# A two-layer graph convolution: the last slot of every fifth chunk fetched row by row on two hardware queues

**Profile.** How to read it: one execution, slowest core, us unless ns; L and a number is a source line. 1 busy time by engine, 2 the same in 40 slices (tenths; PEclk the granted TensorE clock), 3 DMA queues, 4 the chain that set the end, 5 groups by cost and what they waited for, 6 DMA issues and landing times.

```text
span 2078.4 us, 25930 instructions
## 1 busy us (share of the span) xinstructions
PE 1737.5 (84%) x8740; PEld 664.1 (32%) x8740; DVE 778.3 (37%) x2411; ACT 316.9 (15%) x647; POOL 1506.7 (72%) x1596
## 2 busy tenths in 40 slices
PE   3459888888888888888888898888888888888888
PEld 3433333332223323223333333323333233332333
DVE  9944444444444444444442222212222122221221
ACT  7701111111111111111111111001110011100010
POOL 2277777777777777777777777777777777777775
PEclk9969999999999999999999999999999999999999
DMA  9898888888888888888878888888888888888886
GB/s 254 274 329 246 242 242 241 242 242 241 236 238 242 241 242 236 241 238 242 243 227 253 254 256 255 252 249 252 256 255 250 256 254 248 256 253 253 248 249 183
DMA packets 188713, 514.94 MB, mean 248 GB/s; under 512 B 45270, under 2 KB 46957, under 8 KB 187338
## 3 DMA queue, kind: packets, MB, share of 16 engines
q0 software_dynamic: 128576, 422.78, 69.3%
q1 hardware_dynamic: 56374, 90.16, 12.6%
q10 hardware_dynamic: 3638, 0.42, 0.3%
HBM read 472.40 MB, written 40.84 MB: 247 GB/s over the span
## 4 chain that ended last, share of the span: by engine, by line
POOL 68%; issue 23%; DVE 4%; PE 3%; DMA 2%; ACT 0%; SPq 0%; ACTq 0%; DVEq 0%
POOL arena L560 68%; PE ps L1356 2%; DVE w_all L844 1%; PE ps L1232 1%; DVE work L844 1%; DMA table<-factors 1%; DMA table<-arena 0%; DMA arena<-table,idx_all 0%; DVE stats L853 0%; DVE arena L862 0%; DMA src_i<-in_src_dram 0%; PE ps L1224 0%; ACT arena L689 0%; ACT arena L679 0%; PE ps L1364 0%
## 5 line engine op out<-in xcount | busy, mean ns | idle before, releaser
L560 POOL DMA_INDIRECT arena<-table,idx_all x1536 | 1453.9, 947 | 473.5 <-issue 467.3
L1356 PE MATMUL ps<-arena,hots 128*32 128x512 f32 x5048 | 726.1, 608 | 145.3 <-DVE hots L1023 83.4
L1356 PEld LDWEIGHTS ps<-arena,hots 128*32 128x32 f32 x5048 | 184.8, 110 | 660.6 <-issue 453.3
L1023 DVE TENSOR_SCALAR hots<-iota_f,loc_all,arena 128x64 f32<-128x64 f32 (+1 forms) x768 | 237.1, 333 | 372.7 <-DMA arena<-table,idx_all 371.6
L1232 PE MATMUL ps<-arena 128*128 128x512 f32 (+1 forms) x432 | 196.5, 597 | 35.8 <-ACT arena L689 35.8
L1232 PE MATMUL ps<-w_all,arena 128*128 128x512 f32 (+1 forms) x432 | 196.2, 597 | 35.8 <-ACT arena L689 35.8
L679 ACT ACTIVATE arena<-ps,scal 128x512 f32<-128x512 f32 x106 | 72.9, 687 | 926.5 <-PE ps L1420 885.1
L1232 PE MATMUL ps<-arena,work 128*128 128x512 f32 (+1 forms) x432 | 198.1, 602 | 0.0
L1232 PE MATMUL ps<-w_all,work 128*128 128x512 f32 (+1 forms) x432 | 192.4, 589 | 0.0
L1140 DVE SCALAR_TENSOR_TENSOR ps<-ps,scal,arena 128x512 f32<-128x512 f32 x52 | 39.5, 759 | 350.0 <-PE ps L1232 350.0
L1032 DVE TENSOR_SCALAR hots_next<-iota_f,loc_next 128x32 f32<-128x32 f32 x51 | 13.7, 269 | 393.8 <-PE ps L1420 393.8
(11 more groups left out here) (158 smaller groups left out, 725.3 us busy)
## 6 DMA issues: line engine op xcount, KB each, us to landing
arena<-table SPq DMA_DIRECT2D x106, 256.0 KB, 3.9
arena<-table,idx_all POOLq DMA_INDIRECT x1550, 4.1
table<-arena SPq DMA_DIRECT2D x53, 256.0 KB, 4.0
arena<-in_x_dram SPq DMA_DIRECT2D x53, 256.0 KB, 5.6
out_dram<-arena SPq DMA_DIRECT2D x53, 256.0 KB
table<-arena SPq DMA_DIRECT2D x10, 1124.4 KB
arena<-in_x_dram POOLq DMA_DIRECT2D x9, 1120.0 KB, 34.5
w_all<-in_L_gnn_W_dram SPq DMA_DIRECT2D x2, 1024.0 KB, 11.8
```

The lines of the kernel that those rows point to most:

```text
L560: nc.gpsimd.indirect_dma_start(out=rows_of(n, c)[0:rn, 0:RW if L == 0 else D], out_offset=None, in_=table[L][0:NEAR if near else N, :], in ...
L1023: hot = nc.vector.tensor_scalar(hot_of(n, c)[:, cols], iota_f[:, cols], loc, factor_of(i, c), ALU.is_equal, ALU.mult)
L1356: return nc.tensor.matmul(tx_ps[n % 2][strip, :], hot_of(n, c)[:, strip], rows_of(n, c)[:, 0:D], start=start, stop=stop)
```

**Old kernel.**

| | us |
|---|---|
| median of 3 runs | 2082.85 (2082.38 to 2084.41) |
| the profiled execution | 2080.23, its span 2078.4 |
| TensorE busy | 1737.5 (84%) |
| VectorE busy | 778.3 (37%) |
| ScalarE busy | 316.9 (15%) |
| GpSimd busy | 1506.7 (72%) |

**Computes.**

```python
h = relu(layernorm(x))
norm = -dinv[src] * dinv[dst]                 # dinv = rsqrt of the out-degree, 0 where it is 0
def conv(h, W0, W1, b):
    tx1 = segment_sum(h[src] * norm[:, None], dst, num_segments=6250)
    return h @ W0 + tx1 @ W1 + b
g = layer_norm(conv(h, W1_0, W1_1, b1), gamma, beta)
g = where(g >= 0, g, 0.01 * g)
out = x + conv(g, W2_0, W2_1, b2)
```

**Change tried.** The last slot of chunks 5, 10, ..., 50 of either layer (a "lone" slot, 20 in all) is no longer gathered by GpSimd. Its 128 rows are loaded one by one into a buffer of their own, `single_rows`, during the five chunks before it: in each, Sync issues 16 rows and then ScalarE's queue 10, until all 128 are covered. Each issue first reads the row's node from `idx_all` into a register. Each row is cut into 8 pieces (260 bytes in the first layer, 256 in the second). For that the rows of the first table grow from 514 to 520 columns (2,056 to 2,080 bytes), and with them every gathered row of the first layer. The one-hots and matmuls of a lone slot wait on a semaphore of that buffer.

```diff
--- before.py
+++ after.py
@@ -50,7 +50,9 @@
 
     TURN_AT = 18
 
-    RW = D + 2
+    RW = D + 8
+    FW = 2
+    PIECES = 8
 
 
     EP = 125
@@ -82,6 +84,9 @@
     LAST_STRIPS = ((0, 5), (1, 9), (5, 13), (9, SLOTS))
     LAST_BOUNDS = ((1, False, 1), (5, True, 1), (5, False, 2), (9, True, 2), (9, False, 3), (13, True, 3))
     SETS = 3
+    EVERY = 5
+    SP_ROWS, AC_ROWS = 16, 10
+    assert (SP_ROWS + AC_ROWS) * EVERY >= P
     NSC = 6
     HD = D // 2
 
@@ -127,6 +132,7 @@
         gen_rows = arena[0:EP, at_rooms + ROOMS * D:]
         assert at_own + 7 == ROOMS and at_rooms + ROOMS * D + RW >= NT * RW
 
+        single_rows = sb("single_rows", [P, RW])
         hots = sb("hots", [P, 2 * SLOTS * P])
         hots_next = sb("hots_next", [P, 2 * Q])
         w_all = sb("w_all", [P, 2 * KC * D])
@@ -149,7 +155,7 @@
         work = sb("work", [P, 5, D])
         node_vec = sb("node_vec", [TR, 11, NT])
         scal_all = sb("scal_all", [TR, NT, NSC])
-        factors = sb("factors", [TR, NT, RW - D])
+        factors = sb("factors", [TR, NT, FW])
         scal = sb("scal", [P, NC * NSC])
         ones = sb("ones", [P, 1])
         ones_row = sb("ones_row", [1, P])
@@ -257,6 +263,7 @@
         s_tab = sem("table0_out")
 
         s_gath = [[sem(f"slot_rows_in{u}_{c}") for c in range(SLOTS)] for u in range(SETS)]
+        s_single = [sem(f"single_rows_in{L}") for L in range(2)]
         s_pass, s_dpass, s_apass = sem("pool_passed"), sem("vector_passed"), sem("scalar_passed")
         s_hot, s_hotx, s_carry = sem("hot_ready"), sem("next_chunk_hot_ready"), sem("carry_ready")
         s_tx = sem("tx_in_psum")
@@ -297,10 +304,35 @@
         def first_slot(i):
             return i // 4 * GROUP + (SHORT + (i % 4 - 1) * SLOTS if i % 4 else 0)
 
+        lone_chunks = range(EVERY, NC - 2, EVERY)
+
+        def lone(i, c):
+
+            return i in lone_chunks and c == slots_of(i) - 1
+
         def landed(L, i, c):
 
             n = L * NC + i
-            return 16 * sum(c < slots_of(m % NC) for m in range(n % SETS, n + 1, SETS))
+            return 16 * sum(c < slots_of(m % NC) and not lone(m % NC, c) for m in range(n % SETS, n + 1, SETS))
+
+        def singles_in(i):
+
+            return 16 * P * (i // EVERY)
+
+        def single_parts(i):
+
+            share = SP_ROWS + AC_ROWS
+            at = i % EVERY * share
+            return range(at, min(at + SP_ROWS, P)), range(min(at + SP_ROWS, P), min(at + share, P))
+
+        def load_single(engine, L, i, p):
+
+            into = i // EVERY * EVERY + EVERY
+            slot = first_slot(into) + slots_of(into) - 1
+            node = engine.value_load(idx_all[p:p + 1, slot:slot + 1])
+            width = D if L else RW
+            engine.dma_start(single_rows[p:p + 1, 0:width], table[L][bass.ds(node, 1), 0:width],
+                             max_dma_last_dim=4 * width // PIECES).then_inc(s_single[L], 16)
 
         def hot_no(L, i, c):
 
@@ -320,7 +352,7 @@
             return scal[:, bass.ds(i * NSC + n, 1)]
 
         def rows_of(n, c):
-            return rows[n % SETS][:, c, :]
+            return single_rows[:, :] if lone(n % NC, c) else rows[n % SETS][:, c, :]
 
         def hot_of(n, c):
             at = (n % 2 * SLOTS + c) * P
@@ -380,7 +412,7 @@
             sp.wait_ge(s_factor, 1)
             with nc.allow_non_contiguous_dma(reason="the factor in each row of the table"):
                 for n0, n1 in ((ACT_ROWS, TA), (TA, TR)):
-                    sp.dma_start(table_rows[n0:n1, :, D:RW], factors[n0:n1, :, :]).then_inc(s_factor_out, 16)
+                    sp.dma_start(table_rows[n0:n1, :, D:D + FW], factors[n0:n1, :, :]).then_inc(s_factor_out, 16)
             sp.wait_ge(s_scales, 1)
             sp.dma_start(node_scales.rearrange("(p t) c -> p (t c)", t=NT),
                          scal_all[:, :, :].rearrange("p t c -> p (t c)")).then_inc(s_scal_out, 16)
@@ -466,6 +498,15 @@
                         sp.wait_ge(s_t2, i + 3)
                         sp.wait_ge(s_tab1, 16 * 5)
                         load_own(1, i - NC + 4)
+                    if i < lone_chunks[-1]:
+                        if L and i == 0:
+                            sp.wait_ge(s_tx, lone_chunks[-1] + 1)
+                        elif i == 0:
+                            sp.wait_ge(s_factor_out, 48)
+                        elif i % EVERY == 0:
+                            sp.wait_ge(s_tx, L * NC + i + 1)
+                        for p in single_parts(i)[0]:
+                            load_single(sp, L, i, p)
                     sp.wait_ge(s_ready, i + 3)
                     store_chunk(array, i, s)
                     if L == 1 and i <= NC - 3:
@@ -554,6 +595,8 @@
 
                         pool.wait_ge(s_tx, n - SETS + 1)
                     for c in range(slots_of(i)):
+                        if lone(i, c):
+                            continue
                         at = first_slot(i) + c
 
                         rn = REST if at == S - 1 else P
@@ -646,7 +689,7 @@
             act.wait_ge(s_tab, 2 * 16 * (NG - 1))
             act.wait_ge(s_factor, 1)
             with nc.allow_non_contiguous_dma(reason="the factor in each row of the table"):
-                act.dma_start(table[0].rearrange("(p t) n -> p t n", t=NT)[0:ACT_ROWS, :, D:RW],
+                act.dma_start(table[0].rearrange("(p t) n -> p t n", t=NT)[0:ACT_ROWS, :, D:D + FW],
                               factors[0:ACT_ROWS, :, :]).then_inc(s_factor_out, 16)
             act.wait_ge(s_locps, 1)
             nc.scalar.copy(loc_all[:, 0:4 * P], dst_ps[0][:, :]).then_inc(s_loccol, 1)
@@ -715,6 +758,13 @@
                     if i + 2 < NC:
                         copy_own(L, i + 2)
                     copy_txT(L, i)
+                    if i < lone_chunks[-1]:
+                        if L and i == 0:
+                            act.wait_ge(s_tab1, 16 * (NC + 1))
+                        elif i == 0:
+                            act.wait_ge(s_factor_out, 48)
+                        for p in single_parts(i)[1]:
+                            load_single(act, L, i, p)
                     if L == 0:
                         take_std(i)
                         make_sloped(i, i % 2)
@@ -1019,7 +1069,10 @@
                     hot = nc.vector.tensor_scalar(hot_of(n, c)[:, cols], iota_f[:, cols], loc, None, ALU.is_equal)
                 else:
 
-                    dve.wait_ge(s_gath[n % SETS][c], landed(L, i, c))
+                    if lone(i, c):
+                        dve.wait_ge(s_single[L], singles_in(i))
+                    else:
+                        dve.wait_ge(s_gath[n % SETS][c], landed(L, i, c))
                     hot = nc.vector.tensor_scalar(hot_of(n, c)[:, cols], iota_f[:, cols], loc, factor_of(i, c),
                                                   ALU.is_equal, ALU.mult)
                 hot.then_inc(s_hot, 1)
@@ -1347,7 +1400,9 @@
             def slot_ready(L, i, c):
 
                 pe.wait_ge(s_hot, hot_no(L, i, c))
-                if L:
+                if L and lone(i, c):
+                    pe.wait_ge(s_single[L], singles_in(i))
+                elif L:
                     pe.wait_ge(s_gath[(NC + i) % SETS][c], landed(L, i, c))
 
             def strip_sum(L, i, t, c, start, stop):
```

**Effect.** The kernel now needs 15.7% more time.

The changed kernel takes 2409.6 us (median of 8 runs, 2401.61 to 2419.19) against 2082.72 us: ratio 1.1569, 95% interval 1.1543 to 1.1596. It is 327 us slower.

What follows compares the result with a forecast made beforehand. GpSimd's gather issue, about 1.25 us a slot, was taken to set the pace. Moving 20 slots saves 25 us, less 5 us allowed for side costs: 2083 - 25 + 5 = 2063 us, range 2052 to 2125.

Steps and rivals of the forecast that it cites:

- What bounds the kernel before: GpSimd's issue of the gathers sets the pace: about 1.25 us a slot, 18.7 us a chunk of 15 slots.
- 25 us: Gain on GpSimd's queue: 20 slots taken off at 1.25 us each, all on the path.
- The cost of one row: Issue of a single row on Sync or ScalarE: taken as 0.8 us, between 0.52 and 1.11 us in the trace.
- ScalarE in the first layer: 8.0 us of issues between copy and square root, then 10.8 us: a loop of 18.8 us, at the limit.
- Sync in the second layer: Sync's chunk, no layer named: 12.8 us for 16 rows plus at most three old issues, 16.1 of 18.7 us.
- Rows that land a microsecond late: At the lone slot: the last rows may land about a microsecond late, within the 5 us allowance.
- The wider rows: Gathers of layer one: 1% more bytes, within the 5 us allowance.
- The way to the other side that it named: Rows at 1.11 us: Sync needs 21.1 us a chunk, 2.4 over pace in 100 chunks, about 2,320 us; slower overall 0.33.

**Why the prediction was wrong.**

- **What bounds the kernel before: right.** GpSimd's gathers, 1.25 us each, set its pace. With ten of them moved and the queues not full (every tenth chunk, 8 rows a chunk by Sync and 5 by ScalarE) the kernel took 2067.1 us against 2079.8, 12.7 us less, where 10 x 1.25 = 12.5 us stand. That 25 us were there to win with 20 gathers fits this, but no run shows it.
- **The cost of one row: mis-sized, and this decided the outcome.** The prediction took 0.8 us a row, between an issue with the node at hand (0.52 us) and one that loads it (1.11 us), as the new load has no bounds to check. It measured 0.97 us on Sync and 1.12 us on ScalarE: 0.51 and 0.48 us for the load of the index alone, 0.26 and 0.45 us for the issue. Every one of the new rows has a node of its own, so the dear row of the trace was the one to take.
- **ScalarE in the first layer: the main cause.** The prediction saw that its loop had no room (8.0 + 10.8 = 18.8 us against 18.7) and allowed 5 us for this and everything else in the whole kernel. Ten issues took 10.5 to 11 us, the square root of the epilogue came behind them, VectorE waited for it in order with the last slots' one-hots behind, and TensorE waited for those: 22.4 us a chunk, where the kernel before took 18.2 in the mean. The first layer became 238.6 us longer; in it VectorE waited 182.4 us for the root, which it never did before, and 35.7 us for single rows that came late. With 3 rows by Sync and 10 by ScalarE, every tenth chunk, the kernel took 2282.7 us; with the same rows split as 8 and 5 it took 2067.1 us: 215.6 us of difference with no change in what is moved. And in the second layer, which has no square root, ten issues of ScalarE a chunk beside three of Sync cost nothing: that layer was 4.0 us shorter than before.
- **Sync in the second layer: the second cause.** The prediction gave it 16.1 us a chunk against a pace of 18.7; it took 19.1 to 19.9, of which 16 rows are 15.5 and its three old issues some 3.9 us (put at 3.3), and the mean chunk of the layer had taken 18.4 before, as some have 14 slots. To this comes a wait of 3.4 us in every fifth chunk that the prediction did not have: Sync goes on to the next single rows only when the lone slot, which waited for Sync, is summed. Five chunks took 100.8 us instead of 91.9, and the layer became 88.2 us longer. With single rows only in that layer the kernel took 2167.7 us and its first layer was as before. With Sync alone issuing 16 rows a chunk, every eighth chunk, it took 2215.5 us.
- **Rows that land a microsecond late: wrong by a factor of twenty.** A lone slot of the second layer waited 20.2 us (202.3 us over ten), one of the first 3.6 us (35.7 over ten). In the second layer GpSimd and TensorE ran ahead in the chunks between (about 15 us each), as the three buffer sets allow, and the whole lag of Sync was collected at the one slot that it feeds.
- **The wider rows: rightly small.** Alone they gave a ratio of 1.0002.
- **The way to the other side that it named** (about 2,320 us) had one right mechanism, Sync past the pace, but not the one that cost most: it priced Sync at 21.1 us a chunk in both layers and left out ScalarE, whose loop by the same 1.11 us would have been 11.1 + 10.8 = 21.9 us. That sum for the first layer (3.2 us over 18.7 in 50 chunks) and Sync's for the second give 160 + 120 = 280 us, nearer the measured 327, but not layer by layer: the first lost 238.6 us and the second 88.2.
- **The split of each row into eight pieces** that the source asks for shows nowhere: 1920 more packets for ScalarE's 960 rows, two a row, and with one piece asked for the same counts and 2404.8 us.

Two statements of the Trainium skill bear on this. Its page "DMA: Bandwidth & Descriptors", section "Latency and other measured facts", puts the floor of a register load by `tensor_load` at about 600 ns; the trace has medians of 506 and 483 ns and a least of 262, so it is somewhat cheaper here than the page says, and still the greatest part of Sync's row. The same page, section "Issuing engines are not separate DMA queues", says that DMAs from several engines save only the sequencer's time, "which is usually small relative to the DMA itself"; the runs agree that sequencer time is what is traded, and show a case in which it is not small: 0.97 us for 2 KB on Sync.

**What to carry to other kernels.**

Here a DMA per row with its index loaded into a register cost the issuing engine's in-order sequencer about a microsecond, so that 1.25 us of GpSimd for 128 rows were bought with 131 us of Sync and ScalarE (80 rows at 0.97 and 48 at 1.12 us). Budget that, per engine and per chunk, against the pace and not against the engine's busy share, which was 15% for ScalarE. On an engine that also computes, ask which of its instructions stands behind the issues and who waits for it: five issues in a gap of 5.8 us cost nothing that shows, ten cost about 4 us a chunk. Where the engine that is fed late in turn holds up the feeder, add that restart to the feeder's budget. When a cost is only bounded by two rows, take the row that does all the same steps.

**What the runs showed of the hardware.**

The same issue of a one-row DMA lasts 258 ns on Sync and 449 ns on ScalarE.

After its waits TensorE worked at a lower clock for a while. Stretches of the changed kernel, from the idle before a lone slot, and from the first layer up to and after the wait for the one-hots (columns: length, busy us with instructions of PE, PEld, DVE, ACT, POOL, then PEclk, DMA share, GB/s):

```profile
1838.00:1858.00 20.00, 2.82 (x8) 0.58 (x8) 0.69 (x1) 0.00 (x0) 9.33 (x10) 0.50 0.63 210
```

```profile
1001.00:1013.60 12.60, 7.48 (x37) 2.25 (x36) 4.03 (x11) 0.85 (x3) 9.05 (x10) 1.00 0.79 220
1013.60:1019.10 5.50, 5.44 (x24) 1.31 (x25) 3.54 (x15) 0.62 (x1) 0.00 (x0) 0.69 0.31 104
```

In the idle before a lone slot the granted clock was at 0.50, the 1.2 GHz level, and the matmuls on `single_rows` last 1058 ns in the median against 592 for the others. In the first layer the idle of 3.37 us is followed by a stretch at 0.69, part of it at either level, and from the root to the next `take_tx` 6.9 us pass, where 5.9 and 6.4 did in two chunks of the kernel before. What share of the longer chunk is the clock's was not measured. The Trainium skill, "TensorE: Matmul & The Clock Gate", Part 1, has the two levels of 1.2 and 2.4 GHz, and the rows agree.
